# A transposing adjacency kernel: a new order of the eight turns of a chunk, column slots from one chunk later, and a rebuilt last group

**Profiler page.** One profiled execution on the slowest core, in us unless ns is written; L12 is line 12 of the kernel. 1 busy time (PEld: TensorE's weight loads), 2 busy tenths in 40 slices (PEclk: granted clock), 3 DMA queues, 4 the chain that ended last, 5 costly groups with the idle time before them and its releaser, 6 DMA issues.

```text
span 681.0 us, 36257 instructions
## 1 busy us (share of the span) xinstructions
PE 540.5 (79%) x17024; PEld 430.5 (63%) x17024; DVE 608.3 (89%) x436; ACT 412.5 (61%) x671; POOL 149.6 (22%) x175
## 2 busy tenths in 40 slices
PE   6457779896779988796897877799687889779884
PEld 4345667675567765575676755677465677568773
DVE  7688888999889999899898998899988899889995
ACT  0707765675774655768556577567478566567860
POOL 2301111121411133112411114112141113111221
PEclk9868998798899877798988878989788998789998
DMA  8999999999999999999999999999999999999990
GB/s 249 416 421 423 421 421 423 422 421 422 423 422 421 421 423 423 421 422 422 421 423 422 423 421 421 423 422 413 416 422 422 422 422 421 423 384 413 400 359 22
DMA packets 49702, 274.98 MB, mean 404 GB/s; under 512 B 1616, under 2 KB 12368, under 8 KB 19984
## 3 DMA queue, kind: packets, MB, share of 16 engines
q1 hardware_dynamic: 48848, 272.77, 97.7%
q0 software_dynamic: 560, 1.84, 0.7%
q10 hardware_dynamic: 272, 0.13, 0.1%
HBM read 272.63 MB, written 2.10 MB: 403 GB/s over the span
## 4 chain that ended last, share of the span: by engine, by line
DMA 67%; DVE 16%; issue 10%; PE 3%; SPq 2%; DVEq 0%; POOLq 0%; POOL 0%; ACT 0%; ACTq 0%
DMA adj_in<-adj 67%; DVE adj_t L266 16%; PE acc L356 3%; SPq L160 1%; SPq L161 1%; DVEq L260 0%; DVE stats L286 0%; POOLq L65 0%; DVE h L279 0%; PE agg L380 0%; POOL rstd L453 0%; DVE mean_var L291 0%; SPq L186 0%; ACT sums L244 0%; DVE h L346 0%
## 5 line engine op out<-in xcount | busy, mean ns | idle before, releaser
L356 PE MATMUL acc<-adj_t,x_rep 32*64 32x256 f32 x16896 | 525.5, 407 | 133.1 <-DVE adj_t L266 120.6
L266 DVE STREAM_TRANSPOSE adj_t<-adj_in 128x2048 f32<-128x2048 f32 x248 | 550.3, 2283 | 61.0 <-DMA adj_in<-adj 46.8
L356 PEld LDWEIGHTS acc<-adj_t,x_rep 32*64 32x64 f32 x16896 | 415.6, 143 | 239.8 <-issue 154.9
L218 ACT ACTIVATE x_rep<-x_next 32x512 f32<-32x512 f32 (+1 forms) x640 | 402.1, 628 | 229.8 <-PE acc L356 220.3
L447 POOL COPY x_rep<-x_next 128x512 f32<-128x512 f32 x64 | 39.4, 615 | 332.9 <-PE acc L356 332.9
L439 POOL TENSOR_TENSOR x_next<-keep,x_sb 128x512 f32<-128x512 fp8e4 x64 | 70.8, 1107 | 170.5 <-ACT x_rep L218 152.3
L453 POOL TENSOR_TENSOR rstd<-var_eps,neg_half 128x4 f32<-128x4 f32 x16 | 16.3, 1026 | 21.1 <-DVE var_eps L296 21.1
L275 DVE STREAM_TRANSPOSE adj_t<-adj_in 128x2048 f32<-128x2048 f32 (+1 forms) x10 | 17.9, 1854 | 0.7 <-DMA adj_in<-adj 0.7
L319 DVE MEMSET adj_t<- 128x4096 f32 x4 | 13.9, 3472 | 4.2 <-issue 4.2
L380 PEld LDWEIGHTS agg<-fold,sums 128*128 128x128 f32 x128 | 14.9, 191 | 4.0 <-issue 2.7
L380 PE MATMUL agg<-fold,sums 128*128 128x64 f32 x128 | 16.0, 278 | 0.9 <-ACT sums L244 0.9
(11 more groups left out here) (12 smaller groups left out, 6.4 us busy)
## 6 DMA issues: line engine op xcount, KB each, us to landing
adj_in<-adj SPq DMA_DIRECT2D x58, 4096.0 KB, 16.8
adj_in<-adj SPq DMA_DIRECT2D x8, 2048.0 KB, 15.6
adj_in<-adj SPq DMA_DIRECT2D x6, 1024.0 KB, 14.9
adj_in<-u SPq DMA_DIRECT2D x8, 256.0 KB, 4.3
x_sb<-x SPq DMA_DIRECT2D x8, 256.0 KB, 5.4
adj_in<-adj SPq DMA_DIRECT2D x4, 512.0 KB, 11.0
out<-h POOLq DMA_DIRECT2D x7, 256.0 KB, 7.0
out<-h ACTq DMA_DIRECT2D x1, 128.0 KB, 1.9
```

The lines of the kernel that those rows point to most:

```text
L218: last = nc.scalar.activation(to, at, COPY)
L266: nc.vector.transpose(dst[:, i], src).then_inc(turned[q], 1)
L356: return nc.tensor.matmul(acc[r][half * D:(half + 1) * D, 0:COLS], x_rep[part, step, (kq - r) % Q, col:col + D], moving[part], start=start ...
```

**Timings so far.**

| what | before |
|---|---|
| device time, median of 3 (lowest to highest) | 683.77 us (683.39 to 686.59) |
| the profiled execution: its own time / its span | 683.07 us / 681.0 us |
| busy share DVE, PE, ACT, POOL | 89%, 79%, 61%, 22% |
| turn of a quarter by halves, L266: count, mean | 248, 2283 ns |
| products on PE, L356: idle before them, of that until DVE turns (L266) | 133.1 us, 120.6 us |
| DMA: bytes, mean rate | 274.98 MB, 404 GB/s |
| the chain that ended last | DMA 67%, DVE 16%, issue 10%, PE 3% |

**Computes.**

```python
def _layernorm(x, axis=-1, eps=1e-05):
    m = jnp.mean(x, axis=axis, keepdims=True)
    v = jnp.var(x, axis=axis, keepdims=True)
    return (x - m) / jnp.sqrt(v + eps)

P_DROP = 0.1
keep = (u >= P_DROP).astype(x.dtype)
x_drop = x * keep / (1.0 - P_DROP)
return _layernorm(x + jnp.matmul(adj, x_drop), axis=-1)
```

**Modification.** The turns of a chunk are ordered so that all four quarters of row half 0 come before any of row half 1. Column slots begin with chunk 30 instead of 29. In the last group the residual `x` is multiplied by an identity on PE into the banks `agg`, the fold adds onto it (its matrix now holds 1/(1-P_DROP) instead of 1, for all groups), and statistics and centring read `agg`; the sums are copied by halves that match the two folds; the last piece is turned by row halves; the result goes into `x_sb`. The store of group 6 is issued by SyncE behind the last loads instead of by GpSimd.

```diff
-    SPLIT = LC - 2
+    SPLIT = LC - 1
...
-        TURN_ORDER = ((0, 0), (1, 0), (2, 0), (0, 1), (3, 0), (1, 1), (2, 1), (3, 1))
+        TURN_ORDER = ((0, 0), (1, 0), (2, 0), (3, 0), (0, 1), (1, 1), (2, 1), (3, 1))
...
+        def last_sums(q, b):
+
+            to = sums[:, :].rearrange("f (e w q r) -> f q e w r", e=E, w=CW, q=Q, r=B)
+            at = acc[q][:, 0:COLS].rearrange("f (e w r) -> f e w r", e=E, w=CW, r=B)
+            return to[:, q, :, b * WH:(b + 1) * WH], at[:, :, b * WH:(b + 1) * WH]
...
+            sp.wait_ge(row_ready, G - 1)
+            sp.dma_start(out_v[G - 2], h[:, :].rearrange("p (w f) -> p w f", w=CW)).then_inc(late_stored, 16)
             store_last(sp, 1)
+            sp.wait_ge(late_stored, 16)
...
-            for q in range(2):
-                nc.scalar.activation(sums_of(q), acc[q][:, 0:COLS].rearrange("f (n r) -> f n r", r=B), COPY).then_inc(sums_copied, 1)
+            for b in range(HALVES):
+                for q in range(2):
+                    to, at = last_sums(q, b)
+                    nc.scalar.activation(to, at, COPY).then_inc(sums_copied, 1)
...
-                for e in range(E):
-                    nc.vector.transpose(dst[:, e, :, lo:hi], src[:, e]).then_inc(turned[q], 1)
+                for halves in row_parts(j):
+                    for i in halves:
+                        dve.wait_ge(last_loaded[j][i], 16)
+                    part = slice(halves[0] * RH, (halves[-1] + 1) * RH)
+                    for e in range(E):
+                        nc.vector.transpose(dst[:, e, part, lo:hi], src[:, e, part]).then_inc(turned[q], 1)
...
-                nc.vector.scalar_tensor_tensor(out=halves_h(b), in0=agg[b][:, 0:RH * D], scalar=1.0 / (1.0 - P_DROP),
-                                               in1=x_sb[:, g, b * RH * D:(b + 1) * RH * D],
-                                               op0=ALU.mult, op1=ALU.add).then_inc(h_ready, 1)
+                nc.vector.tensor_tensor(halves_h(b), agg[b][:, 0:RH * D], x_sb[:, g, b * RH * D:(b + 1) * RH * D], ALU.add).then_inc(h_ready, 1)
...
-            dve.wait_ge(out_stored, (G - 1) * 16)
             for b in range(HALVES):
-                add_residual(G - 1, b)
...
+                last = x_sb[:, 0, b * RH * D:(b + 1) * RH * D].rearrange("p (n d) -> p n d", d=D)
+                nc.vector.tensor_tensor(last, agg[b][:, 0:RH * D].rearrange("p (n d) -> p n d", d=D),
+                                        mean_var[:, tiles, 0:1].broadcast_to([P, RH, D]), ALU.subtract).then_inc(centred, 1)
...
+            def place_x(b):
+                nc.tensor.matmul(agg[b][:, 0:RH * D], identity[:, :], x_sb[:, G - 1, b * RH * D:(b + 1) * RH * D], start=True, stop=False)
...
-            fold_group(0)
-            fold_group(1)
+            for b in range(HALVES):
+                pe.wait_ge(sums_copied, G * Q + Q + (b + 1) * 2)
+                pe.wait_ge(sums_added, (b + 1) * 2)
+                fold_group(b, onto=True)
...
-                    store(g - 1)
+                    if g < G - 1:
+                        store(g - 1)
```

More of the change, by code:

```diff
@@ L82, in build @@
         fold = sb("fold", [P, D])
+        identity = sb("identity", [P, P])
         sums = sb("sums", [P, TILES * P])
@@ L95, in build @@
                           for n in range(SPLIT, LC) for a in range(STEPS) for i in range(HALVES)}
-        last_loaded = [sem(f"last_loaded{i}") for i in range(len(LAST_PIECES))]
+        last_loaded = [[sem(f"last_loaded{j}_{i}") for i in range(HALVES)] for j in range(len(LAST_PIECES))]
         x_loaded = [sem(f"x_loaded{i}") for i in range(PIECES)]
@@ L114, in build @@
         out_stored = sem("out_stored")
+        late_stored = sem("late_stored")
         last_stored = [sem(f"last_stored{i}") for i in range(HALVES)]
@@ L148, in used_before, with row_parts @@
             return s // STEPS * Q + (s % STEPS + 1) * E
+        def row_parts(j):
+            return ((0,), (1,)) if j == len(LAST_PIECES) - 1 else ((0, 1),)
         def halves_h(b):
             return h[:, b * RH * D:(b + 1) * RH * D]
+        def last_sums(q, b):
+            to = sums[:, :].rearrange("f (e w q r) -> f q e w r", e=E, w=CW, q=Q, r=B)
+            at = acc[q][:, 0:COLS].rearrange("f (e w r) -> f e w r", e=E, w=CW, r=B)
+            return to[:, q, :, b * WH:(b + 1) * WH], at[:, :, b * WH:(b + 1) * WH]
         def store_last(eng, b):
@@ L155, in store_last @@
             eng.dma_start(out_v[G - 1][:, b * WH:(b + 1) * WH, :],
-                          halves_h(b).rearrange("p (w f) -> p w f", w=WH)).then_inc(last_stored[b], 16)
+                          x_sb[:, 0, b * RH * D:(b + 1) * RH * D].rearrange("p (w f) -> p w f", w=WH)).then_inc(last_stored[b], 16)
             eng.wait_ge(last_stored[b], 16)
@@ L203, in _ @@
                     sp.dma_start(slot_columns(m)[:, i * RH:(i + 1) * RH, cols],
-                                 adj_v[G - 1, i, :, :, k + cols.start:k + cols.stop]).then_inc(last_loaded[j], 16)
+                                 adj_v[G - 1, i, :, :, k + cols.start:k + cols.stop]).then_inc(last_loaded[j][i], 16)
+            sp.wait_ge(row_ready, G - 1)
+            sp.dma_start(out_v[G - 2], h[:, :].rearrange("p (w f) -> p w f", w=CW)).then_inc(late_stored, 16)
             store_last(sp, 1)
+            sp.wait_ge(late_stored, 16)
         @block.scalar
@@ L269, in turn_last @@
                 q, lo, hi = LAST_PIECES[j]
-                dve.wait_ge(last_loaded[j], 32)
                 dve.wait_ge(quarter_used, LC * Q + q + 1)
@@ L273, in turn_last @@
                 dst = adj_t[:, q, :].rearrange("p (e k n r) -> p e n k r", e=E, k=HB, n=TILES, r=B)
-                for e in range(E):
-                    nc.vector.transpose(dst[:, e, :, lo:hi], src[:, e]).then_inc(turned[q], 1)
+                for halves in row_parts(j):
[4 more added lines that the diff above has]
+                        nc.vector.transpose(dst[:, e, part, lo:hi], src[:, e, part]).then_inc(turned[q], 1)
             def add_residual(g, b):
                 dve.wait_ge(agg_ready, 2 * g + b + 1)
-                nc.vector.scalar_tensor_tensor(out=halves_h(b), in0=agg[b][:, 0:RH * D], scalar=1.0 / (1.0 - P_DROP),
-                                               in1=x_sb[:, g, b * RH * D:(b + 1) * RH * D],
-                                               op0=ALU.mult, op1=ALU.add).then_inc(h_ready, 1)
+                nc.vector.tensor_tensor(halves_h(b), agg[b][:, 0:RH * D], x_sb[:, g, b * RH * D:(b + 1) * RH * D], ALU.add).then_inc(h_ready, 1)
             def row_stats(g, b):
-                dve.wait_ge(h_ready, HALVES * (g + 2) + b + 1)
-                for n in range(b * RH, (b + 1) * RH):
-                    nc.vector.bn_stats(out=stats[:, n, :], in_=h[:, n * D:(n + 1) * D]).then_inc(stats_ready, 1)
+                if g < G - 1:
+                    dve.wait_ge(h_ready, HALVES * (g + 2) + b + 1)
+                    rows = halves_h(b)
+                else:
+                    dve.wait_ge(agg_ready, 2 * g + b + 1)
+                    rows = agg[b]
+                for k in range(RH):
+                    nc.vector.bn_stats(out=stats[:, b * RH + k, :], in_=rows[:, k * D:(k + 1) * D]).then_inc(stats_ready, 1)
             def aggregate_stats(g, b):
@@ L330, in _ @@
             dve.wait_ge(quarter_used, G * C * Q + len(LAST_PIECES))
-            for q in range(2, Q):
-                dst = sums[:, :].rearrange("f (n q r) -> f q n r", q=Q, r=B)[:, q]
-                nc.vector.tensor_copy(dst, acc[q][:, 0:COLS].rearrange("f (n r) -> f n r", r=B)).then_inc(sums_added, 1)
-            dve.wait_ge(out_stored, (G - 1) * 16)
             for b in range(HALVES):
-                add_residual(G - 1, b)
+                for q in range(2, Q):
+                    to, at = last_sums(q, b)
+                    nc.vector.tensor_copy(to, at).then_inc(sums_added, 1)
+            dve.wait_ge(x_next_ready[0], CHUNKS)
+            for b in range(HALVES):
                 row_stats(G - 1, b)
@@ L341, in _ @@
                 tiles = slice(b * RH, (b + 1) * RH)
-                rows = halves_h(b).rearrange("p (n d) -> p n d", d=D)
-                nc.vector.tensor_tensor(rows, rows, mean_var[:, tiles, 0:1].broadcast_to([P, RH, D]), ALU.subtract).then_inc(centred, 1)
+                last = x_sb[:, 0, b * RH * D:(b + 1) * RH * D].rearrange("p (n d) -> p n d", d=D)
+                nc.vector.tensor_tensor(last, agg[b][:, 0:RH * D].rearrange("p (n d) -> p n d", d=D),
+                                        mean_var[:, tiles, 0:1].broadcast_to([P, RH, D]), ALU.subtract).then_inc(centred, 1)
                 dve.wait_ge(centred, G + b)
                 dve.wait_ge(rstd_ready, (G - 1) * HALVES + b + 1)
-                nc.vector.tensor_tensor(rows, rows, rstd[:, tiles].rearrange("p (n d) -> p n d", d=1).broadcast_to([P, RH, D]),
+                nc.vector.tensor_tensor(last, last, rstd[:, tiles].rearrange("p (n d) -> p n d", d=1).broadcast_to([P, RH, D]),
```

(42 more changed lines are left out.)

**Forecast.** The prediction took the loads to bound the kernel before, and a loop of PE and DVE turns the changed one. Its terms: 683.8 + 34 - 1.2, about 716 us; it gave 715 us, 8 in 10 between 703 and 722.

**After the run.** Run time went up by 6.8%.

The changed kernel takes 730.32 us (median of four, 729.72 to 732.77) against 684.13 us of the kernel before (median of four, 683.39 to 686.59): ratio 1.068, 95% interval 1.066 to 1.070. It is 6.8% slower. The profiled execution's span grew from 681.0 to 727.7 us, by 46.7 us.

The account below looks back on a forecast made before the run.

Parts of the forecast that it names:

- What the change does to the waits: (3,0) waits for PE's last quarter, PE's next chunk for (3,0) and (0,1): a closed loop, 20 us over 29 chunks.
- The length of the round: PE's chunk to chunk in the new loop: 21.2 us, plus the fold's 2.0 us in seven chunks, 14 us.
- The pace it was compared with: Chunk interval of the kernel before, bound by the loads: 20.48 us, so the loop costs 0.7 us a chunk.
- The later column slots, "nothing": One chunk fewer in column slots helps only the loads, which then have slack: no gain.
- The tail, "about 1.2 us off": At the end, two residuals of 0.42 us leave DVE and halved copies start the first fold sooner: about 1.2 us off.
- The other side, 682 us if the clock no longer fell: PE's clock stays up: loop about 19.5 us, loads stay the bound, only the tail gains: 682 us; faster 0.05.
- Why the loads could not help: Slots freed a turn earlier help only the loads, now less than full, which cannot give the loss back: nothing.

**Why the prediction was wrong.**

The prediction said slower, by the right mechanism, and 715 us, 703 to 722; it came out at 730 us. So 31 us of loss were forecast and 46 us measured. (Its terms add up to 716.6 us; 715 was the figure it gave.) The step that failed is the pace of the kernel before, with which the new loop was compared; a smaller part was missed at chunk 29 and in the tail.

**What the change does to the waits: right, and it is the main cause.** The kernel is slower because turning (3,0) (quarter 3 of the columns, row half 0) ahead of (0,1) closes a loop: PE's quarter 3 frees the buffer for turn (3,0) of the next chunk, DVE then makes (3,0) and (0,1), and only then can PE start that chunk. With the old order put back and all else of the change kept, the kernel took 685.3 us against 684.8 us for the kernel before; with the new order put alone into the kernel before, it took 727.0 us. In the changed kernel PE's idle time ahead of its products is 177.7 us instead of 133.1 us, and it is the same 5.25 to 5.32 us ahead of every chunk from 1 to 29.

**The length of the round: right.** A round is the time from PE's start of one chunk to its start of the next. 21.2 us were forecast without a fold, and the fold's 2.0 us in every fourth chunk, so 21.6 us on the mean over chunks 0 to 28. Measured there: 21.67 us, and 21.15 us in the rounds without a fold. With the fold moved behind quarter 3, out of the loop, the kernel took 717.9 us, 12.4 us less; 14 us had been put down to it.

**The pace it was compared with: this term was mis-sized.** The prediction took "20.48" us for a chunk before, from one interval late in the kernel, 581.14 to 601.62 us. Over chunks 0 to 28 of the kernel before the mean is 20.08 us: 17 of the 28 rounds last 19.8 to 19.95 us, and 8 about 20.5 us; the rows that the prediction read lie in two of these 8. The loads' rate on the page says the same: 8.39 MB a chunk at 421 GB/s is 19.9 us. So over the 28 rounds from chunk 0 to chunk 28 the loss was 44.4 us (28 x 1.59), where the prediction's terms give 31.6 (28 x 0.7 and six folds of 2.0 us). The mis-sized pace is 28 x 0.40 = 11 us of the 15 that were missed. When two nearly equal numbers are subtracted and the difference is multiplied by 28, each has to be a mean over many rounds: an error of 2% in one of them became 11 us.

**The later column slots, "nothing": wrong once they meet the new order.** Chunk 29, now among those turned in the new order, was counted as one more round of 0.7 us and a fold, 2.7 us. It started 24.35 us after chunk 28, where the kernel before needed only 18.20 us, as PE could start chunk 29 after two turns instead of five. With the column slots from chunk 29 again, and the rest of the change kept, these 24.35 us became 17.85 us, about 1.6 us of it because the low clock fell into another chunk, and the kernel took 727.7 us, 2.6 us less.

**The tail, "about 1.2 us off" for two residuals fewer on DVE and copies by halves: given back.** Behind the last product the tail did get 1.0 us shorter. But with the old order of turns the last product itself ended 1.55 us later than in the kernel before: 0.8 us of it stand where the product of `x` with the identity, 1.13 us, has come onto PE ahead of the last piece, when PE is still working off turns, and 0.75 us in turns that ended later, a division that is read from one execution of each and was not tested. With the old order the rest of the change came out at 1.0015 times the kernel before (1.0004 to 1.0027).

**The other side, 682 us if the clock no longer fell: rightly given little.** In the changed kernel the granted clock is 0.81 to 0.91 of full speed in the four rounds from 498.05 us to 585.03 us, and over the kernel the products of a chunk without a fold take PE 15.4 to 16.8 us, against 14.07 us at full clock. The Trainium skill, "TensorE: Matmul & The Clock Gate", section "HAM oscillation — how this bites in real kernels", describes a kernel whose TensorE falls to the low clock in every iteration because it waits in every one; this trace agrees, with 5.3 us of idle time and 15.4 us or more of products in every round. With seven unneeded products put into PE's gap behind every chunk, PE ran at full clock in 11 of 20 chunks, and the kernel took 701.7 us. At full clock the products took 14.07 us and the round 19.32 us, near the 19.5 us that the prediction gave for this case; where the clock fell, 15.76 and 20.99 us. So within the loop what PE loses to the clock is lost to the kernel. That the kernel would be back at 682 us with the clock up in every chunk is not shown.

**Why the loads could not help.** They were the bound before, at 421 GB/s, and an order of the turns that frees slots earlier looks good for them. But the loads were already at their rate; freeing slots earlier only lets them run ahead, and when DVE and PE need 21.67 us for what the loads bring in 20.08, the mean rate falls, here from 404 to 378 GB/s.

**What to carry to other kernels.**

Before moving an operation ahead of another, write down what each waits for and who waits for both: if the one moved needs the consumer's last buffer and the consumer's next start needs the operation behind it, a loop is closed, and its length is a sum of rows that the profile already shows. Compare that sum with the mean distance of many rounds, not with one. An engine that looks free at the end, PE here, may still be behind its producer, and work put on it there can lengthen the path.

**What the runs showed of the hardware that was not expected.**

In the changed kernel with seven unneeded products put behind every chunk, after the same 3.29 us of them and the same 2.03 us of idle time, TensorE's products of a chunk took 14.07 us in one chunk and 15.76 us in another (granted clock 1.00 and 0.92 over the 21 us around them), 11 and 9 times of 20. So idle time alone, as seen in these rows, does not settle whether the clock falls from 2.4 to 1.2 GHz for a while. And this kernel became 28.6 us faster, 701.7 against 730.3 us, by products that nobody reads.
